# Two-layer graph kernel: six of sixteen score groups computed on VectorE, and the third block's layer-2 products placed at later positions

### What is the reference?

```python
h = relu(layernorm(x))                       # x: 8192 x 128, f32
h1, h2 = h @ a[:128], h @ a[128:]            # the scores: two dot products per row
e = leaky_relu(h1 + h2.T, 0.01)
x = x + softmax(where(adj > 0, e, -9e15), axis=1) @ h          # adj: 8192 x 8192 int32
h = relu(layernorm(x))
x = x + (adj==1)@(h@w1) + (adj==2)@(h@w2) + (adj==3)@(h@w3) + bias
```

### What does the change do?

`BY_DVE` groups are scored on VectorE: one multiplication of the four tiles with both score vectors, broadcast over the partitions by a DMA, and one sum over the 128 columns. TensorE's ten groups go to one PSUM bank (the last one to another), and VectorE copies them out after the loop in six copies. The load of the exponential's table moves ahead of the Relu of the last two chunks, and the 8-bit conversion no longer saturates. The first value tiles are split off (two tiles, then six), the weighing of later value groups comes two units earlier, the column mean and the scale of the layer-2 weights come 14 units later. In the third block (i = 2) the eight direct units stand at positions 10, 13, ... 31 in place of 3, 7, ... 31.

```diff
+BY_DVE = (2, 5, 7, 10, 13, 15)
+BY_PE = [k for k in range(NCH) if k not in BY_DVE]
+PE_RUNS = [(0, 1), (3, 4), (6, 6), (8, 9), (11, 12), (14, 14)]
...
+    elif i == 2:
+        at = [UB - 1 - (old - 1 - k) * 24 // old for k in range(old)]
     else:
         at = [UB - 1 - (old - 1 - k) * UB // old for k in range(old)]
...
                     nc.scalar.activation(a8[:, n % KEPT, :], raw[:, n % RAW, :], ACT.Copy, scale=MARK,
-                                         saturate=True).then_inc(kept, 1)
+                                         saturate=False).then_inc(kept, 1)
...
+                    if c == NLC - 1:
+                        nc.scalar.activation(warm[:, :], std0[:, 0:1], ACT.Exp, scale=0.0).then_inc(warmed, 1)
...
-                nc.scalar.activation(warm[:, :], std0[:, 0:1], ACT.Exp, scale=0.0).then_inc(warmed, 1)
-                convert(0)
-                convert(1)
+                for n in range(EARLY):
+                    convert(n)
...
-                weigh_values(0)
+                weigh_values(0, 0, 2)
+                weigh_values(0, 2, LC)
...
-                    if i == 0 and n % 4 == 3 and n // 4 + 1 < NLC:
+                    if i == 0 and n % 4 == 1 and n // 4 + 1 < NLC:
                         weigh_values(n // 4 + 1)
...
-                def take(k):
-                    dve.wait_ge(scored, k + 1)
-                    got = bank[:, 2 + k % 2, 0:2 * CH].rearrange("p (t k) -> p t k", k=2)
-                    nc.vector.tensor_copy(h1c[:, k * CH:(k + 1) * CH], got[:, :, 0])
-                    nc.vector.tensor_copy(h2c[:, k * CH:(k + 1) * CH], got[:, :, 1]).then_inc(taken, 1)
...
+                def dot(k):
+                    at, m = k * CH, BY_DVE.index(k)
+                    dve.wait_ge(normed0, at + CH)
+                    dve.wait_ge(across_in, 16)
+                    if m:
+                        dve.wait_ge(dotted, m)
+                    dve.sem_inc(dve_step, 1)
+                    nc.vector.tensor_tensor(product, h[:, at:at + CH, 0:D].unsqueeze(1).to_broadcast([P, 2, CH, D]),
+                                            across.unsqueeze(2).to_broadcast([P, 2, CH, D]), ALU.mult
+                                            ).then_inc(multiplied, 1)
+                    dve.wait_ge(multiplied, m + 1)
+                    nc.vector.reduce_sum(hc[:, :, at:at + CH], product, AX).then_inc(dotted, 1)
...
-                    if c >= 3:
-                        for k in range((c - 3) * KC, (c - 2) * KC):
-                            take(k)
-                dve.wait_ge(taken, NCH)
+                    if c >= 4:
+                        dot(BY_DVE[c - 4])
+                dve.wait_ge(scored, NPE - 1)
+                for first, last in PE_RUNS[:-1]:
+                    take(first, last)
+                dot(BY_DVE[-1])
+                dve.wait_ge(scored, NPE)
+                take(*PE_RUNS[-1])
...
-                    if i == 0 and n % 4 == 1:
-                        value_tails(n // 4)
                     masks(n)
+                    if n == 0:
+                        value_tails(1)
+                    elif i == 0 and n % 4 == 2 and n // 4 + 1 < NLC:
+                        value_tails(n // 4 + 2)
```

More of the change, by code:

```diff
@@ L37 @@
 NLC = NT // LC
+BY_DVE = (2, 5, 7, 10, 13, 15)
+BY_PE = [k for k in range(NCH) if k not in BY_DVE]
+NPE = len(BY_PE)
+PE_RUNS = [(0, 1), (3, 4), (6, 6), (8, 9), (11, 12), (14, 14)]
 EPS = 1e-5
@@ L51 @@
 KEPT = 12
+EARLY = 2
 MASKS = 3
@@ L727, in pairs_of, with fast_layers @@
     return factors[:, :].rearrange("p (t k d) -> p t k d", t=NT, k=2)
-def fast_layers(nc, ident, x, adjG, a2, w1, bias, a8d, rise_row, part_row, x1, out, bad):
+def fast_layers(nc, ident, x, adjG, a2, a_rows, w1, bias, a8d, rise_row, part_row, x1, out, bad):
     FIN, WEIGH, NCK = 2 * TB, 5, len(CHUNKS)
@@ L765, in fast_layers @@
         var0, std0, rstd0, shift0 = (ph.sb(n, [P, NT]) for n in ("var0", "std0", "rstd0", "shift0"))
-        h1c, h2c, nh2, z, srise, off, src, srcs = (
-            ph.sb(n, [P, NT]) for n in ("h1c", "h2c", "nh2", "z", "srise", "off", "src", "srcs"))
+        hc = ph.sb("hc", [P, 2, NT])
+        h1c, h2c = hc[:, 0, :], hc[:, 1, :]
+        nh2, z, srise, off, src, srcs = (
+            ph.sb(n, [P, NT]) for n in ("nh2", "z", "srise", "off", "src", "srcs"))
         grown, lifted, head = (ph.sb(n, [P, 2, NT]) for n in ("grown", "lifted", "head"))
@@ L792, in fast_layers @@
         made, loaded = ph.sem("made"), slots("loaded", NLC)
[L793 to L796, removed]
+        counted0, averaged0, biased0, rooted0, inverted0, shifted0, normed0 = named(
+            "counted0", "averaged0", "biased0", "rooted0", "inverted0", "shifted0", "normed0")
+        multiplied, dotted, turned0, hT_ready0, scored, taken, wide_one, totalled, meant, mean_out = named(
+            "multiplied", "dotted", "turned0", "hT_ready0", "scored", "taken", "wide_one", "totalled", "meant", "mean_out")
         ended0, crossed, spread, topped0, bounded, exped, paired, risen, rise_out, rowed, rowed_out, warmed = named(
@@ L800, in fast_layers @@
         weighted, headed, tailed = named("weighted", "headed", "tailed")
-        a_in = ph.pool_dma_sem("a_in")
+        a_in, across_in = ph.pool_dma_sem("a_in"), ph.pool_dma_sem("across_in")
         a8_in, used = slots("a8_in", SLOTS), slots("used", SLOTS)
@@ L813, in fast_layers @@
         tiles = x.rearrange("(t p) d -> p t d", p=P)
+        across = rise[:, 1, 0:2 * D].rearrange("p (k d) -> p k d", k=2)
+        product = tmp[:, :, :].rearrange("p (k t) d -> p k t d", k=2)
         total = part[:, :, :].rearrange("p k w -> p (k w)").rearrange("p (t d) -> p t d", d=D)
@@ L930, in heads @@
                     act.wait_ge(scaled, 5)
-                    act.wait_ge(tailed, NLC)
+                    act.wait_ge(tailed, NLC + 1)
                     for k in range(2):
@@ L936, in heads, with weigh_values @@
                                              ACT.Copy, scale=scale[:, 0:1]).then_inc(upper, 1)
-                def weigh_values(g):
+                def weigh_values(g, first=0, to=LC):
                     act.wait_ge(scaled0, 1)
                     act.wait_ge(totalled, g + 1)
-                    for t in range(g * LC, (g + 1) * LC):
+                    for t in range(g * LC + first, g * LC + to):
                         nc.scalar.activation(h[:, t, :], h[:, t, :], ACT.Copy, scale=srcs[:, t:t + 1]
@@ L955, in _ @@
                         for k in range((c - 2) * KC, (c - 1) * KC):
[L956 to L959, removed]
-                nc.scalar.activation(warm[:, :], std0[:, 0:1], ACT.Exp, scale=0.0).then_inc(warmed, 1)
-                convert(0)
-                convert(1)
+                            if k in BY_PE:
+                                m = BY_PE.index(k)
+                                act.wait_ge(turned0, m + 1)
+                                if m >= 2:
+                                    act.wait_ge(scored, m - 1)
+                                nc.scalar.activation(hT[:, m % 2, :], bank[:, m % 2, :], ACT.Copy).then_inc(hT_ready0, 1)
+                for n in range(EARLY):
+                    convert(n)
                 act.wait_ge(bounded, 2)
@@ L972, in _ @@
                     i, pos, p = UNITS[n]
-                    if n >= 2:
+                    if n >= EARLY:
                         convert(n)
-                    if i == 0 and n % 4 == 3 and n // 4 + 1 < NLC:
+                    if i == 0 and n % 4 == 1 and n // 4 + 1 < NLC:
                         weigh_values(n // 4 + 1)
@@ L1014, in _ @@
                 nc.gpsimd.memset(nth[:, :], 1.0 / N).then_inc(wide_one, 1)
+                pool.dma_start(rise[:, 1, 0:2 * D], a_rows.partition_broadcast(P)).then_inc(across_in, 16)
                 pool.dma_start(wt[:, :], w1).then_inc(w_in, 16)
@@ L1018, in _ @@
                 for c in range(NLC):
-                    pool.wait_ge(norm_seen, (c + 1) * KC)
+                    pool.wait_ge(normed0, (c + 1) * LC)
                     now = h[:, span(c), 0:D]
@@ L1026, in _ @@
                 for g in range(NLC):
+                    if g == 0:
+                        pool.wait_ge(weighted, 2)
+                        nc.gpsimd.tensor_copy(ef[:, 0:2, 0, :], h[:, 0:2, :]).then_inc(headed, 1)
                     pool.wait_ge(weighted, (g + 1) * LC)
-                    nc.gpsimd.tensor_copy(ef[:, span(g), 0, :], h[:, span(g), :]).then_inc(headed, 1)
-                    if g == 0:
+                    at = g * LC + 2 * (g == 0)
+                    nc.gpsimd.tensor_copy(ef[:, at:(g + 1) * LC, 0, :], h[:, at:(g + 1) * LC, :]).then_inc(headed, 1)
+                    if g == 3:
                         for k in range(2):
@@ L1201, in judge, with take, value_tails @@
                                             ALU.max).then_inc(judged, 1)
-                def take(k):
-                    dve.wait_ge(scored, k + 1)
-                    got = bank[:, 2 + k % 2, 0:2 * CH].rearrange("p (t k) -> p t k", k=2)
```

(66 more changed lines are left out.)

### What did one profiled run look like?

How to read it: one execution, slowest core, us unless ns; L and a number is a source line. 1 busy time by engine, 2 the same in 40 slices (tenths; PEclk the granted TensorE clock), 3 DMA queues, 4 the chain that set the end, 5 groups by cost and what they waited for, 6 DMA issues and landing times.

```text
span 1304.4 us, 33507 instructions
## 1 busy us (share of the span) xinstructions
PE 1234.8 (95%) x14800; PEld 986.0 (76%) x14800; DVE 921.1 (71%) x1291; ACT 593.3 (45%) x536; POOL 63.1 (5%) x65
## 2 busy tenths in 40 slices
PE   4878979996999999999999999999999999999997
PEld 3878979995998898888888888888788654444443
DVE  6378898886879878977887788678766545564323
ACT  5777756655675576467357623762453010000000
POOL 3321100000000000000000000000000000000000
PEclk9999999998999999999999999999999999999999
DMA  9049999999999899789867966694664291973312
GB/s 324 17 170 420 420 418 414 419 418 421 350 405 418 346 364 420 300 294 422 357 259 282 420 259 257 255 419 181 233 231 182 69 367 57 332 281 137 140 54 67
DMA packets 91365, 378.24 MB, mean 290 GB/s; under 512 B 8576, under 2 KB 25024, under 8 KB 58448
## 3 DMA queue, kind: packets, MB, share of 16 engines
q1 hardware_dynamic: 76368, 348.19, 67.7%
q0 software_dynamic: 6400, 23.66, 5.2%
q10 hardware_dynamic: 8448, 4.20, 1.1%
HBM read 326.17 MB, written 49.84 MB: 288 GB/s over the span
## 4 chain that ended last, share of the span: by engine, by line
PE 76%; DMA 14%; DVE 4%; ACT 4%; issue 1%; SPq 0%; ACTq 0%; DVEq 0%
PE fp_bank L1409 18%; PE fp_bank L1381 14%; DMA fp_adj<-in_adjG 14%; PE fp_bank L1361 14%; PE fp_bank L1359 13%; PE fp_bank L1363 13%; ACT fp_a L893 2%; PE fp_bank L1457 1%; DVE fp_seen L1114 1%; PE fp_bank L1399 1%; DVE fp_both L1094 1%; ACT fp_values L952 1%; DVE fp_stats L1218 1%; PE fp_bank L1448 1%; PE fp_bank L1435 1%
## 5 line engine op out<-in xcount | busy, mean ns | idle before, releaser
L1094 DVE SCALAR_TENSOR_TENSOR fp_both<-fp_rise,fp_ranks,fp_a 128x1024 f32<-128x1024 f32 x512 | 633.5, 1282 | 182.4 <-issue 128.0
L1359 PE MATMUL fp_bank<-fp_ef,fp_both 128*128 128x129 f16 x4096 | 719.7, 220 | 19.8 <-DVE fp_ef L1211 13.6
L1361 PE MATMUL fp_bank<-fp_ef,fp_both 128*128 128x129 f16 x4096 | 720.0, 224 | 0.0
L1363 PE MATMUL fp_bank<-fp_ef,fp_both 128*128 128x129 f16 x4096 | 719.4, 219 | 0.0
L893 ACT ACTIVATE fp_a<-fp_adj 128x2048 fp8e4<-128x2048 int32 x256 | 479.2, 1906 | 142.4 <-DMA fp_adj<-in_adjG 133.4
L1359 PEld LDWEIGHTS fp_bank<-fp_ef,fp_both 128*128 128x128 f16 x4096 | 398.8, 97 | 35.4 <-issue 22.3
L1361 PEld LDWEIGHTS fp_bank<-fp_ef,fp_both 128*128 128x128 f16 x4096 | 401.3, 98 | 13.4 <-issue 0.3
L1363 PEld LDWEIGHTS fp_bank<-fp_ef,fp_both 128*128 128x128 f16 x4096 | 410.0, 100 | 0.0
L1381 PE MATMUL fp_bank<-fp_a,fp_values 128*128 128x512 fp8e4 x896 | 213.3, 381 | 11.2 <-ACT fp_part L906 11.2
L1409 PE MATMUL fp_bank<-fp_adj,fp_values 128*128 128x512 fp8e4 x832 | 184.8, 381 | 0.0
L1409 PEld LDWEIGHTS fp_bank<-fp_adj,fp_values 128*128 128x128 f16 x832 | 81.7, 98 | 95.3 <-issue 1.7
(11 more groups left out here) (116 smaller groups left out, 397.8 us busy)
## 6 DMA issues: line engine op xcount, KB each, us to landing
fp_adj<-in_adjG SPq DMA_DIRECT2D x256, 1024.0 KB, 14.5
a_scratch<-fp_a SPq DMA_DIRECT2D x144, 256.0 KB, 15.8
fp_adj<-a_scratch SPq DMA_DIRECT2D x52, 512.0 KB, 6.2
fp_both<-a_scratch SPq DMA_DIRECT2D x20, 512.0 KB, 6.5
fp_values<-in_x SPq DMA_DIRECT2D x8, 512.0 KB, 7.2
fp_xin<-in_x POOLq DMA_DIRECT2D x8, 512.0 KB, 6.0
x_scratch<-fp_xin POOLq DMA_DIRECT2D x8, 512.0 KB, 6.7
fp_ef<-x_scratch POOLq DMA_DIRECT2D x2, 2048.0 KB, 17.7
```

What stands on the lines that cost most here:

```text
L1094: nc.vector.scalar_tensor_tensor(out=both[:, n % MASKS, jj, :, :].rearrange("p w k -> p (w k)").bitcast(F32), in0=rise[:, i % 2, :], scala ...
L1359: nc.tensor.matmul(acc(i, t), hi, ef[:, j, 0, :], start=fresh, stop=False, skip_group_check=True)
L1361: nc.tensor.matmul(acc(i, t), hi, ef[:, j, 1, :], start=False, stop=False, skip_group_check=True)
L1363: last = nc.tensor.matmul(acc(i, t), lo, ef[:, j, 0, :], start=False, stop=False, skip_group_check=True)
```

### What were the times without the change?

| | |
|---|---|
| median of 3 runs | 1306.3 us (1304.31 to 1306.6) |
| profiled execution, its span | 1306.03 us, 1304.4 us |
| TensorE matmul busy | 1234.8 us (95%) |
| VectorE busy | 921.1 us (71%) |
| ScalarE busy | 593.3 us (45%) |
| GpSimd busy | 63.1 us (5%) |
| DMA busy in the 40 slices, in tenths | 9049999999999899789867966694664291973312 |
| chain that ended last | TensorE 76%, DMA 14%, VectorE 4%, ScalarE 4% |

### Did it help?

Run time went down by 0.79%.

The changed kernel takes 1295.38 us (median of 4 runs, 1295.11 to 1296.07) against 1306.11 us (4 runs) before: ratio 0.9921, 95% interval 0.9904 to 0.9938. That is 10.7 us less, where 19 us were forecast. Its profiled execution took 1295.14 us, with a span of 1291.9 us.

The account below looks back on a forecast made before the run. The prediction took the copy of `row` and the adjacency loads to bound the kernel to about 300 us, then TensorE; 10 us (prologue) + 9 us (third block) = 19 us, giving 1287 us, 1278 to 1298 in 8 of 10 cases.

Parts of the forecast that it names:

- The scores come 8 to 9 us earlier: Prologue: six groups fewer take 17 us off TensorE, VectorE gets 14.6 us of dot products; scores 8 to 9 us earlier.
- The table load ahead of the first exponential goes: 2 us: Prologue: the 1.28 us table load just before the first exponential goes, the two before it no longer bind; 2 us.
- The copy of `row` 10 us earlier, and the DMA stretch with it: End of prologue: the copy at about 71.5 us, not 81.22 us, moving the whole DMA-bound adjacency stretch 10 us earlier.
- one more value tail: Prologue: one more value tail now stands before the copy of `row`, a cost of 1.2 us.
- I count 9 us of the 11.2: Third block: sums ready at position 10 remove TensorE's 11.2 us standstill; with masks late for a unit or two, 9 us.
- Afterwards TensorE is the bound and keeps both gains: After the third block: TensorE bounds the kernel and keeps 10 + 9 = 19 us, giving 1287 us.
- The feared collapse of the prologue: Prologue: dot products and GpSimd collisions delay the last Relu; with masks starved in the third block, 1312 us; slower 0.06.

### Why was the prediction right on the prologue and lost most of the third block's gain?

The forecast of 1287 us was a sum of 10 us for the prologue and 9 us for the third block's new order. The measured 1295.4 us lie in the upper part of its range of 1278 to 1298 us, 8 us over it. The main cause of the 10.7 us gained is that the sync engine's queue takes up its loads of the adjacency 10 us earlier; VectorE's copy of `row` holds them back. With the third block's old order put back, the prologue's change alone took 1297.9 us (8.2 us gained against 1306.1 us), and with the copy of `row` moved three units later and nothing else, the changed kernel went from 1295.4 to 1301.7 us, although TensorE's first products still came 12.1 us earlier than before. The main cause of the 8 us missed is one new wait of TensorE in the fourth block, 5.9 us for ScalarE's copy of the third block's layer-2 sums: with this copy moved from position 7 to position 4 of the fourth block, the changed kernel took 1287.4 us, and the wait was gone. That this meets the forecast of 1287 us so closely is partly luck: the prologue was worth 8.2 us and not 10, and the new order, with the copy moved, 10.6 us and not 9.

- **"The scores come 8 to 9 us earlier" was right.** The last copy of scores ended at 62.2 us before and at 53.0 us after, 9.2 us earlier. A dot product costs 1.22 us for the sum, as estimated, and 1.54 us on average for the multiplication, where 1.22 us was assumed, because one of the six collided with GpSimd. VectorE's timeline of the changed kernel:

```profile
42.22 0.17 DVE L1265 SCALAR_TENSOR_TENSOR fp_shift<-fp_mv,fp_rstd 128x8 f32<-128x8 f32 x1
44.25 3.15 DVE L1235 TENSOR_TENSOR fp_tmp<-fp_values,fp_rise 128x1024 f32<-128x1024 f32 x1 [1.86 <-ACT fp_values L965]
...
50.48 1.21 DVE L1235 TENSOR_TENSOR fp_tmp<-fp_values,fp_rise 128x1024 f32<-128x1024 f32 x1
```

  GpSimd's addition over the same stretch:

```profile
44.15 2.17 POOL L1041 TENSOR_TENSOR fp_part<-fp_part,fp_values 128x1024 f32<-128x1024 f32 x1 [4.94 <-ACT fp_values L965]
```

  It ended at 46.32 us, and the multiplication took 3.15 us where the free one took 1.21 us. The Trainium skill, "SBUF — State Buffer", section "Who interferes with whom", says that a VectorE instruction with two SBUF inputs contends with a GpSimd instruction that reads SBUF, and that the port pair which they share is an exclusive lock; the trace agrees, with 3.15 us against 1.21 us, and an end 1.08 us behind GpSimd's. This multiplication is not on the chain, so it cost nothing here.

- **"The table load ahead of the first exponential goes: 2 us" was right.** The exponential started at 67.22 us before and at 56.24 us after, 11.0 us earlier, 1.8 us more than the scores. Of the loads, the one for the exponential's table is not gone but moved: at 39.49 us, ahead of the Relu of the last two chunks, it is on the chain with its 1.28 us, a cost that the 9.2 us already contain. Several parts of the prologue changed at once and no run separates them; these shares are read off the timelines.

- **"The copy of `row` 10 us earlier, and the DMA stretch with it" was right.** It came at 71.12 us instead of 81.14 us, and the end of the third block moved by 10.8 us with the prologue's change alone. The forecast's own terms (8 to 9 us for the scores, 2 us for the table load, less 1.2 us for one more value tail) add up to 8.8 to 9.8 us, a little under the 10 us that it states; measured were 9.2 us, 1.8 us and a loss of 1.0 us between the exponential and the copy, 10.0 us.

- **"I count 9 us of the 11.2" was right up to the end of the third block and wrong as a gain of the program.** The forecast took TensorE's wait of 11.2 us at the third block's first direct unit and deducted 2.2 us for masks that come late. With the new order alone in the kernel before, that block ended 9.8 us earlier, yet the program only 3.5 us. The size came out near 9 us because two misses nearly cancel: TensorE waited 3.2 us for masks, and the direct unit behind the old wait, 3.57 us instead of 1.73 us, became 1.8 us shorter, which the forecast had not counted.

- **"Afterwards TensorE is the bound and keeps both gains" is the step that failed.** The forecast saw no later wait that could take the gain back. TensorE ended the third block 20.0 us earlier and lost 7.5 us again, since the span is only 12.5 us shorter. The same dependence that had stopped it in the third block waits in the fourth: its first direct unit stands at position 2, and needs sums that ScalarE copies out at position 7, after a conversion that waits for its load. Before, that copy ended at 407.30 us, and TensorE reached the unit at 408.64 us, so nobody waited, by a margin of 1.3 us. After, TensorE came 20.0 us earlier, and the copy only 12.9 us earlier; the difference of 7.1 us used up the margin and left a wait of 5.9 us. The first direct unit then took 3.57 us instead of 1.73 us, 1.8 us more: 7.7 us together. The stretch by windows of the changed kernel (window, its width, busy us and instructions of TensorE, weight loads, VectorE, ScalarE, GpSimd, granted clock, DMA share, GB/s):

```profile
380.00:388.70 8.70, 8.70 (x147) 8.43 (x145) 6.58 (x16) 4.23 (x4) 0.00 (x0) 1.00 1.02 415
388.70:394.70 6.00, 0.15 (x4) 0.03 (x1) 6.00 (x14) 5.06 (x5) 0.90 (x1) 0.74 1.03 426
394.70:399.00 4.30, 4.30 (x22) 2.10 (x23) 3.78 (x19) 1.99 (x3) 0.57 (x1) 0.57 1.01 409
399.00:410.00 11.00, 11.00 (x173) 10.06 (x171) 8.56 (x8) 7.37 (x4) 0.00 (x0) 1.00 1.03 424
```

  The granted clock falls to 0.74 of full speed as the mean of the idle 6 us and is 0.57 in the 4.3 us behind it, mostly the lower of its two levels, 1.2 GHz. The Trainium skill, "TensorE: Matmul & The Clock Gate", section "What's actually happening", says that the throttled state is the default and activity releases it; the trace agrees, with 0.57 after the wait and 1.00 from 399 us on.

- **The ledger.** VectorE first reads the third block's row sums at 406.41 us before, at 395.64 us with the prologue's change alone and at 386.45 us with both: 10.8 us from the prologue and 9.2 us from the order are 20.0 us. Less 7.5 us in the fourth block they are the 12.5 us of the span. The measured time fell by less, 10.7 us: the profiled executions took 1.6 us more than their span before and 3.2 us after. The three other kernels with the new prologue show 3.0 to 3.2 us there, and the kernel before with the new order alone 1.7 us, so this difference of about 1.5 us comes with the prologue's change; what it is, the runs do not show.

- **The feared collapse of the prologue did not come.** The fear was that the dot products and GpSimd's sums would hold up VectorE's statistics and so the last Relu. It was not delayed: its chunk ended at 47.6 us, against 52.6 us before. Collisions with GpSimd's sums were there already: VectorE's step that computes the variance, 0.17 us when free, took up to 1.60 us before and up to 0.98 us after, and ended within 0.1 us of GpSimd's sum.

### What carries over to other kernels?

When a wait is removed by moving work inside one stage, look at the same dependence in the next stage: the work that now arrives earlier may reach it before its partner, which is still paced by DMA. A stage that shows no wait in the profile may only just have none; compare the times at which both sides arrive, here 407.30 us for the end of the copy and 408.64 us for the unit that needs it, before counting the gain as kept. What TensorE gains beyond that margin, while its partner does not move with it, comes back as a wait. When a DMA-bound stretch follows a prologue, what counts is the instruction that lets the queue load again, not the first product on TensorE.

### What did the runs show of the hardware that was not expected?

ScalarE's table loads fell from five, all in the prologue, to two there and one later. ScalarE's timeline of the kernel before:

```profile
59.39 1.28 ACT L960 ACT_TABLE_LOAD   x1
60.69 0.20 ACT L960 ACTIVATE fp_warm<-fp_std 128x1 f32<-128x1 f32 x1
60.91 1.28 ACT L893 ACT_TABLE_LOAD   x1
62.20 3.71 ACT L893 ACTIVATE fp_a<-fp_adj 128x2048 fp8e4<-128x2048 int32 x2
65.93 1.28 ACT L964 ACT_TABLE_LOAD   x1
67.22 0.26 ACT L964 ACTIVATE fp_src<-fp_off 128x64 f32<-128x64 f32 x1
```

A saturating copy to 8 bits behind an exponential brought a table load of 1.28 us, and the next exponential another. In the changed kernel the exponential's table is loaded at 39.49 us, the copies no longer saturate, and no load appears until the square root at 192.09 us; the conversion takes the same time (1906 ns mean in both kernels). No run changes the saturation alone. The Trainium skill, "ScalarE: Activation LUTs", section "What ACT_TABLE_LOAD costs", gives 1283 ns for the load, as here, and 1380 ns more for draining at each switch. The trace does not show the second part: the load at 60.91 us starts 0.02 us after the instruction before it ends, and the conversion starts 0.01 us after the load.
